# Three tiles of expert rows summed on GpSimd, and VectorE's sums of rows placed between its sums of products

**Profile.** How to read it: one execution, slowest core, us unless ns; L and a number is a source line. 1 busy time by engine, 2 the same in 40 slices (tenths; PEclk the granted TensorE clock), 3 DMA queues, 4 the chain that set the end, 5 groups by cost and what they waited for, 6 DMA issues and landing times. The chain is left out here.

```text
span 1407.2 us, 24145 instructions
## 1 busy us (share of the span) xinstructions
PE 1329.2 (94%) x8442; PEld 1070.7 (76%) x8442; DVE 853.9 (61%) x1519; ACT 486.5 (35%) x764; POOL 509.8 (36%) x359
## 2 busy tenths in 40 slices
PE   7999999998899999999889999999999999999974
PEld 5777778776667777776567888888877899999963
DVE  6776666687888888887644665555561442222246
ACT  4222233243466666565754111111111233323310
POOL 1122222234543434432330038411160875563044
PEclk9999999999899999999999999999999999999997
DMA  7992000003664555447100014220001443542247
GB/s 259 325 327 84 0 0 0 0 16 120 182 176 140 168 162 161 148 140 206 28 23 0 24 66 151 97 80 23 23 23 49 182 141 139 185 164 82 73 138 239
DMA packets 85035, 159.83 MB, mean 114 GB/s; under 512 B 8576, under 2 KB 61952, under 8 KB 81536
## 3 DMA queue, kind: packets, MB, share of 16 engines
q1 hardware_dynamic: 78688, 124.19, 28.0%
q0 software_dynamic: 6272, 34.61, 7.0%
HBM read 109.22 MB, written 69.47 MB: 127 GB/s over the span
## 5 line engine op out<-in xcount | busy, mean ns | idle before, releaser
L1526 ACT ACTIVATE b_pf<-b_rt,b_zero 128x1024 f32<-128x1024 f32 x128 | 142.9, 1116 | 119.8 <-PE b_rt L1197 119.3
L1366 DVE TENSOR_REDUCE b_mx<-b_rt 128x4 f32<-128x1024 f32 x128 | 156.3, 1221 | 35.9 <-PE b_rt L1185 35.4
L2058 DVE SCALAR_TENSOR_TENSOR residual<-c_yp,c_shared,residual 128x512 f32<-128x512 f32 x144 | 103.8, 745 | 114.9 <-PE c_yp L43 110.5
L41 PE MATMUL c_fc<-c_xh,c_w 128*128 128x512 f32 x352 | 137.7, 391 | 0.0
L43 PE MATMUL c_fc<-c_xh,c_w 128*128 128x512 f32 x352 | 137.1, 389 | 0.0
L42 PE MATMUL c_fc<-c_xl,c_w 128*128 128x512 f32 x352 | 136.9, 389 | 0.0
L41 PE MATMUL c_fc<-c_ring,c_xTl 128*128 x312 | 105.6, 338 | 3.2 <-issue 3.2
L2196 ACT ACTIVATE c_s<-c_fc 128x512 f32<-128x512 f32 x44 | 26.3, 598 | 232.5 <-PE c_fc L43 226.9
L43 PE MATMUL c_fc<-c_ring,c_xTh 128*128 x312 | 101.3, 325 | 0.0
L42 PE MATMUL c_fc<-c_ring,c_xTh 128*128 x312 | 101.0, 324 | 0.0
L1878 POOL TENSOR_TENSOR c_w<-c_wraw,c_zero 128x1536 fp32r<-128x1536 f32 x9 | 24.8, 2750 | 202.5 <-DMA c_wraw<-in_c_ws 108.5
(11 more groups left out here) (402 smaller groups left out, 3498.5 us busy)
## 6 DMA issues: line engine op xcount, KB each, us to landing
weights_b<-b_pack SPq DMA_DIRECT2D x128, 200.0 KB
c_eraw<-in_c_we POOLq DMA_DIRECT2D x8, 2176.0 KB, 9.5
b_pack<-b_hi SPq DMA_DIRECT2D x56, 256.0 KB, 2.5
c_rows_in<-in_b_ctx SPq DMA_DIRECT2D x39, 256.0 KB, 9.8
c_rows_out<-in_b_ctx SPq DMA_DIRECT2D x39, 256.0 KB, 9.9
c_xe<-c_rows_in SPq DMA_DIRECT2D x39, 256.0 KB, 3.0
c_rows_out<-c_ye SPq DMA_DIRECT2D x39, 256.0 KB, 2.1
c_wraw<-in_c_ws SPq DMA_DIRECT2D x11, 768.0 KB, 4.2
```

The costliest lines, as they stand in the source:

```text
L41: nc.tensor.matmul(out, ll, rh, start=start, stop=False)
L1366: nc.vector.tensor_reduce(out=mx[:, :, 2 * p:2 * p + 2].rearrange("p t e -> p e t"), in_=rt[:, 0:2, :].rearrange("p e (t s) -> p e t s", s ...
L1526: nc.scalar.activation(pf[:, s:s + 2, :], rt[:, 2:4, :], ACT.Exp, scale=XD ** -0.5, bias=zero[:, :]).then_inc(e_done, 1)
L2058: nc.vector.scalar_tensor_tensor(out=X[:, t, :], in0=yp[:, (n * 4 + k) % 3, :], scalar=shared[:, t:t + 1], in1=X[:, t, :], op0=ALU.mult, o ...
```

**Starting point.**

- time, median of 3 runs: 1399.88 us (1399.16 to 1401.53)
- span of the profiled execution: 1407.2 us
- PE busy: 1329.2 us (94%)
- DVE busy: 853.9 us (61%)
- POOL busy: 509.8 us (36%)
- DVE's share of the chain that ended last: 3%

**Reference program.**

```
h1 = einsum('nc,efc->enf', xf, expert_fc1); h2 = einsum('nc,efc->enf', xf, expert_fc2)
out_e = einsum('enf,ecf->enc', silu(h1) * h2, expert_proj)      # 8 experts
y = einsum('ne,enc->nc', combine, out_e)                        # two experts of each token
shared = (silu(xf @ shared_fc1.T) * (xf @ shared_fc2.T)) @ shared_proj.T
y = y + sigmoid(xf @ shared_gate_w.T) * shared
x = x + y
```

**Patch.** Pool sums the first expert rows of tiles 0 to 2, in two operations a tile (a product with the gain in place, then an addition to X), after it has issued its gathers of first rows and before it issues those of second rows. VectorE sums the first rows of the other 13 tiles. Its sums are no longer three loops: the held products' four groups are each followed or preceded by some sums of first or second rows. Stores wait on a semaphore of their own that counts the third terms; three more semaphores order the new steps. The number of gathers, stores and matmuls, and their order on their engines, stay as they were.

```diff
+    POOLED = 3
...
             for t in range(NT):
-                sp.wait_ge(summed, NT + t + 1)
+                sp.wait_ge(finished, t + 1)
                 sp.dma_start(out_dram[:, t, :], X[:, t, :]).then_inc(stored, 16)
...
                 gather(t, 0, early)
+            for t in range(POOLED):
+                pool.wait_ge(landed0[t % 3], 16 * (t // 3 + 1))
+                nc.gpsimd.tensor_tensor(early[:, t, :], early[:, t, :], gain[:, 0, t:t + 1].to_broadcast([P, C]), ALU.mult).then_inc(weighted, 1)
+                pool.wait_ge(weighted, t + 1)
+                nc.gpsimd.tensor_tensor(X[:, t, :], X[:, t, :], early[:, t, :], ALU.add).then_inc(pooled, 1)
             pool.wait_ge(ye_done, SLOTS + 3)
             for t in range(NT):
                 gather(t, 1, late)
...
                 nc.vector.scalar_tensor_tensor(out=X[:, t, :], in0=(early, late)[k][:, t, :], scalar=gain[:, k, t:t + 1],
-                                               in1=X[:, t, :], op0=ALU.mult, op1=ALU.add).then_inc(summed, 1)
-
-            for t in range(NT):
-                expert_sum(t, 0)
-            pair_low(6)
-            pair_low(7)
-            for g in range(G):
+                                               in1=X[:, t, :], op0=ALU.mult, op1=ALU.add).then_inc(finished if k else summed, 1)
+
+            def held_sums(g):
                 for k in range(4):
                     t = 4 * g + k
                     dve.wait_ge(dm_done, t + 1)
-                    dve.wait_ge(summed, t + 1)
+                    if t < POOLED:
+                        dve.wait_ge(pooled, t + 1)
+                    else:
+                        dve.wait_ge(summed, t + 1 - POOLED)
                     nc.vector.scalar_tensor_tensor(out=X[:, t, :], in0=sum_at(g, k), scalar=shared[:, t:t + 1],
                                                    in1=X[:, t, :], op0=ALU.mult, op1=ALU.add).then_inc(dadded, 1)
-            for t in range(NT):
-                expert_sum(t, 1)
+
+            def expert_sums(a, b, k):
+                for t in range(a, b):
+                    expert_sum(t, k)
+
+            expert_sums(POOLED, 9, 0)
+            held_sums(0)
+            pair_low(6)
+            pair_low(7)
+            expert_sums(9, 12, 0)
+            held_sums(1)
+            expert_sums(0, 4, 1)
+            expert_sums(12, 14, 0)
+            held_sums(2)
+            expert_sums(4, 8, 1)
+            expert_sums(14, 16, 0)
+            held_sums(3)
+            expert_sums(8, 16, 1)
```

More of the change, by code:

```diff
@@ L1813, in feed_forward @@
         ph_done, pl_done, pm_done, dm_done, dadded = (sem(k) for k in ("ph_done", "pl_done", "pm_done", "dm_done", "dadded"))
-        summed, freed = sem("summed"), sem("ring_freed")
+        summed, pooled, weighted, finished, freed = sem("summed"), sem("pooled"), sem("weighted"), sem("finished"), sem("ring_freed")
         block = mem.enter_context(nc.Block())
```

**After the run.** The edit hardly moved the run time (-0.29%).

The kernel after the change takes 1395.88 us (median of 8 runs, 1392.74 to 1399.64), the kernel before in the same runs 1400.14 us (8 runs, 1398.20 to 1402.77). The ratio is 0.9971, 95% interval 0.9958 to 0.9984: 4.1 us faster by the ratio, 2.2 to 5.9 by its interval. The forecast was 1394.5 us with a range of 1390.5 to 1399.5.

A forecast was written before the change was run, and what follows sets the result against it. VectorE was taken to bound the end: 1361.5 + 31.3 of work + 2.3 of gap gave 1395.1, 7.4 us earlier; 2 us taken back for delayed gathers left a gain of 5.4. Predicted 1394.5 us, range 1390.5 to 1399.5.

The forecast's parts named there:

- VectorE sets the end, through its work and 7.7 us of waits for products: Kernel's end before the change: 33.3 of 41.1 us are VectorE's work, the other 7.7 waits the old order can't fill.
- Pool's six operations, 8.3 us, fit in before it may gather second rows: Pool, between its last first-row gather at 1354.4 and 1367.34: six operations take 8.3 us and fit.
- Three sums taken from VectorE save it 2.0 us: VectorE's first-row sums: moving three to Pool takes 2.0 us off, leaving 45 sums and two subtractions, 31.3 us.
- One gap of 2.3 us, ahead of the first product: VectorE in the new order: one wait of about 2.3 us before the first held product, none later.
- VectorE ends 33.6 us from its first sum: VectorE's end: 1361.5 + 31.3 of work + 2.3 of gap, near 1395.1, 7.4 us earlier than before.
- VectorE's sums of rows hold up Pool's gathers, so take back 2 us: Second-row gathers: some 10 us of SBUF sums among them delay them; 2 us taken back, leaving gain 5.4.
- the strongest way to the other side: VectorE's row sums stop Pool altogether; last rows about 1402, span 2 us over the old; slower by over 0.2%: 0.07.
- last rows at 1394: End of second-row gathers: otherwise 1387.4, with half of 10 us as delay and their landing about 1394.
- A store tail of 4.7 us: After VectorE's last sum: the span ended 4.7 us later before the change, used as the store's time.
- 8 us earlier, not 15: Stores of finished tiles: the first ones were to start some 15 us earlier than before.

**Why the prediction was right in sign and size, and where its steps failed.**

The measured gain is 4.3 us between the medians (1400.14 to 1395.88), 5.4 had been forecast. The main cause is the order of VectorE's sums, not the three tiles on Pool: with the new order and no tile on Pool the kernel took 1395.45 us against 1399.75, also 4.3 us; with Pool's tiles and the old order it took 1402.16 us, ratio 1.0011, so nothing was won.

How the order gains is read from one trace of each kernel, from VectorE's first sum of expert rows on. In a second profile of the kernel before, this stretch took 43.8 us, with the new order alone 38.7. The order acts in three ways:

- It doesn't hold up the first gather of second rows. With only one group of product sums moved into VectorE's long run of sums of rows, that gather took 0.94 instead of 4.59 us, and VectorE no longer waited 2.81 us for the last rows. That kernel took 1395.62 us against 1399.80.
- It shortens VectorE's waits for products: from 3.8 us to 2.4 in the same kernel, to 0.2 with the whole new order and no tile on Pool.
- It lets stores start before the last sums. The tail from the last sum to the end was 5.2 us with one group moved and no early store, and 2.9 with the whole new order and no tile on Pool, both with the last sum 35.9 us from the first. In the kernel before it was 3.7, behind a last sum that came 4.2 us later. With the stores held until twelve tiles were done the tail was 7.6 us and the kernel took 1405.02 us, part of it by a gather that was held again.

With the long run of sums left whole and four sums of second rows put ahead of the last products, the first gather took 4.81 us again and the kernel 1396.72 us against 1399.80, with an interval that reaches from 4.8 us faster to no change. The times don't tell it from the kernel with one group moved (1395.62 us).

Point by point:

- "VectorE sets the end, through its work and 7.7 us of waits for products": half wrong, and the first step that failed. The profile before had caught an execution in which the last three products came up to 2.1 us apart. A second profile of the same kernel has waits of 1.17 and 2.65 us for products and one of 2.81 us for the last gathered rows. The new order does remove the waits for products, but they were 3.8 us, and close to VectorE stood the chain of 16 gathers, 1.25 us apart.
- "Pool's six operations, 8.3 us, fit in before it may gather second rows": wrong. They took 7.9 us, near the forecast (1355.10 to 1363.03), but Pool had 4 us until the last store landed, not the 13 that the profile before showed Pool idle; that execution's last slots were late. The last store landed at 1359.06 and the first gather started at 1363.19, 4.1 us later. Without Pool's tiles the stretch from the first sum to the end is 38.7 us, with them 41.8.
- "Three sums taken from VectorE save it 2.0 us": wrong. VectorE waited 3.3 us for Pool's sums instead. Pool's operations also slow the sums that run beside them: with the old order thirteen sums took 14.50 us, where sixteen take 10.68 with Pool not computing.
- "One gap of 2.3 us, ahead of the first product": its size was right. In the kernel after it can't be seen, as six sums took 6.29 us instead of 4.0 there.
- "VectorE ends 33.6 us from its first sum": it was 38.8. Forty-five sums of 0.667 and two subtractions of 0.69 are 31.4 us of work (the prediction had 31.3, and 33.3 where the kernel before has 33.4). With 2.3 of slowed sums, 3.3 of waits for Pool and 1.7 for rows that makes 38.7.
- "VectorE's sums of rows hold up Pool's gathers, so take back 2 us": the mechanism is right, its place was not. The old order suffered, by 3.6 to 5.9 us on one gather, and so did the new one in the trace with the stores held back, by 3.5; in the kernel after the 16 gathers took 20.6 us from first start to last end, against 20 at 1.25 each. So the strongest way to the other side, in which the sums stop Pool altogether, did not come either. The landing was sized too small: last rows at 1394 leave it 1.6 us behind 1387.4 and 5 of delay, and the last one took 5.39.
- "A store tail of 4.7 us": it shrank to 2.9, as stores of finished tiles had gone out while VectorE still summed. The first store starts 19.4 us from the first sum, 27.3 in the second profile before: 8 us earlier, not 15.

That the total came near is in part luck, as errors met: the waits that went were fewer, Pool's share cost in the traces instead of saving, and the end of the held gather and the shorter tail, which had not been counted, made up for most of it.

**What to carry to other kernels.**

When VectorE sums tiles from SBUF in one long run, look at what GpSimd starts meanwhile: a gather on the critical chain can be held until the run ends, so put work that reads PSUM at the moment when the gather becomes ready. Here one group of sums moved in this way took 3.2 us off by the timed ratio, in part by shorter waits for products. Before work is moved to an idle engine, check that it is idle in an undisturbed execution and what it has to start next; and compare such tails from a common event, not from the start of the span.

**What the runs showed of the hardware that was not expected.**

- A GpSimd gather of 128 rows keeps GpSimd busy for 0.95 us beside product sums. If it starts within VectorE's run of sums with two SBUF inputs it may stay until the run is over: 6.84, 4.59, 4.81 and 4.47 us in four executions, ending 0.89, 0.91, 0.90 and 0.91 us after VectorE turned to products. Most gathers inside such runs, some 55 in the eight traces, passed in 0.94 to 1.50 us. What decides between the two wasn't found.
- GpSimd's tensor operations and VectorE's sums, all on SBUF, slow each other: where VectorE summed all the while, six GpSimd operations cost it 5.8 us, about 1 us each.
- Stores in flight lengthen the landing of gathers: median 3.6 to 3.7 us with no early stores, 4.6 to 5.0 with them.
- Executions of one kernel differ by 5 us and more (the kernel before took 1394.56 to 1408.74 us in 29 runs), so that a single profile can mislead in just the waits that a change is about.
